# Near-key attention products on 128 rows with zero-filled values, and two steps moved ahead

## The chip, the cores and the metric

The kernel runs on one core of a Trainium2 chip. The metric is the device time of one execution in microseconds (us); the median over several runs is given. A core has five engines with queues of their own: TensorE (PE, the matrix products), VectorE (DVE), ScalarE (ACT), GpSimd (POOL) and SyncE (SP, which issues the DMAs here). They wait for each other by semaphores.

## The reference

Input `x` is 4 sequences of 1024 tokens with 256 channels, in float32. It is layer-normalised, and the output is `x + attention(xn) + ffn(xn)`. The attention is RWKV-6: five token-shifted mixes of `xn`, whose mixing weights come from a small low-rank network, give the decay, the keys, the values, the receptance (here: queries) and a gate; then, for each of 4 heads of 64 channels, a scan over the tokens:

```
def step(S, inp):
    ri, ki, vi, di = inp
    kv = ki[:, None] * vi[None, :]
    y = ri @ (S + uh[:, None] * kv)
    S = di[:, None] * S + kv
    return (S, y)
```

`y` is normalised for each head, multiplied by the gate and projected. The feed-forward part has a gate and an up matrix (704 x 256) and a down matrix (256 x 704); weights and activations are rounded to FP4 in blocks of 16 along the contraction, each block with its own scale: `fp4_linear(silu(fp4_linear(xn, w_gate)) * fp4_linear(xn, w_up), w_down)`.

## The kernel before

The tokens are worked through in 8 chunks of 128 (`step` 0 to 7), with the 4 sequences side by side. For each chunk the scan is replaced by products: a chunk has 16 units (4 sequences x 4 heads, `u`), and in each unit the weights between queries and keys of the chunk are built level by level. At level n (0 to 6) the queries in the odd blocks of 2^n tokens meet the keys in the even blocks beside them (`level`, L386), and between levels queries and keys are rescaled by products of decays (`rescale` on DVE, L1070; `last_queries`, L1082, for the last level). The results are kept in two tiles of SBUF: `near` (128 keys x 16 units x 64 queries) takes levels 0 to 5, that is, keys and queries within the same half of the chunk, where partitions 0 to 63 hold the lower half's keys and 64 to 127 the upper half's. `far` (same shape) serves the queries of the upper half: its partitions 64 to 127 are a copy of the upper half of `near`, and 0 to 63 take level 6, the lower keys. `keep_level` on DVE writes levels 0 to 3 into `near`, `keep_block` on ACT levels 4 and 5, and `keep_far` on ACT (L689) fills `far`.

`recurrence` on PE (L453) waits for the last rescale (`s_up`) and then adds into PSUM tile `pair[0]`: first queries x `state` (L461), which is what earlier chunks left; then, once `keep_far` is through, the transposes of the next chunk's normalised input (`head_transposes`, L310); then, for each of 8 pairs of head and sequence (`hb`) and each head `q` of the pair, one product for the lower 64 queries (L470: the lower 64 keys in `near` times the values `vv`) and one for the upper 64 (L471: all 128 keys in `far` times `vv`). That makes 32 products a chunk; a float32 product is two instructions on PE, so 64. The two write the lower and the upper 64 partitions of the same PSUM columns. `vv` holds the values, 128 tokens x 16 units x 64, and is copied out of PSUM by ACT (L835).

Every engine has one list of work in a fixed order, written out in its `front`, `levels` and `finish`. The feed-forward work of a chunk (8 units `u` of gate and up products, 4 rows `b` of down products) is laid between the attention's steps; rows 1 to 3 run over into the next chunk's `front`. Around the change the lists read:

- PE: `level` 5, `gate` 3, `level` 6, `up` 3, `recurrence`, `hidden_transposes` 0 (L376), transposes of the keys (L483), gate and up of unit 4, `down` 0 (L383), the new state's products (L492), `hidden_transposes` 1, which waits for `add_down` 0 (`s_fo`), the low-rank products (L501).
- DVE: `rescale` 5, `row_normalise` 0 (L918), the product of unit 3 (`ffn_product`, L1023), `last_queries` (L1087), `ffn_round` 0 (L922, L924), `ffn_scale` 1, `ffn_round` 1; then in `front`: `y_bonus` (L1125), `shift_mix` (L995), `y_stats` (L1133), the product of unit 4, `add_down` 0 (L1057), `add_state`.
- ACT: `keep_block` 5, silu of unit 3 (L733), absolute values of hidden row 0 (`hidden_abs`, L741), `keep_far` (L692, L696), `last_keys` (L706), `head_xnt` (L654, L656), absolute values of row 1; then in `front` the copy of transposed row 0, the state's decay (L781).
- POOL: scaling of row 0 (`scale_hidden`, L1321), `shift` (L1303), scaling of row 1.

Of the kernel before, what the change touches and what calls it, by code (L numbers as in the profile page):

```python
# [26 lines left out]
P = 128  # L27
# [4 lines left out]
HS = 64  # L32
# [9 lines left out]
KEPT = 3  # L42
# [58 lines left out]
def before(step, n=1):  # L101

    return step * n
# [13 lines left out]
def build(nc, x, vecs, w_lora, b_lora, td_a, td_b, w_proj, w_gu, w_dn, ident, masks, head_ones, out):  # L117
    with ExitStack() as ctx:
        def sb(name, shape, dt=F32):
            return ctx.enter_context(nc.sbuf_tensor(name, shape, dt))  # L120
# [44 lines left out]
        bon = sb("bon", [P, B, H])  # L165
        near = sb("near", [P, UNITS, HS])
        far = sb("far", [P, UNITS, HS])
        ktok = sb("ktok", [P, HALVES * B, P])
        state = sb("state", [P, HALVES * B, P])
        yy = sb("yy", [P, B, C])  # L170
# [132 lines left out]
        def _(pe):  # L303
# [149 lines left out]
            def recurrence(step, more=True):  # L453

                pe.wait_ge(s_up, through(step, 7))
                pe.wait_ge(s_keep, before(step, KEPT) + 2)
                if later(step):
                    pe.wait_ge(s_state, before(step))
                for hb in range(HBS):
                    for t in (slice(0, HS), slice(HS, L)):  # L460
                        pe.matmul(pair[0][t, hb * P:(hb + 1) * P], rr[:, hb, t], state[:, hb, :], start=(hb % 4 == 0), stop=False)  # L461
                pe.wait_ge(s_keep, through(step, KEPT))
                if more:
                    head_transposes(step + 1)
                for hb in range(HBS):
                    h, b = hb // B, hb % B
                    to, n = pair[0][:, hb * P:(hb + 1) * P], b * HALVES + h
                    for q in range(2):
                        u = q * HBS + hb
                        pe.matmul(to[0:HS, q * HS:(q + 1) * HS], near[0:HS, u, :], vv[0:HS, n, q], start=False, stop=(hb % 4 == 3 and q == 1))  # L470
                        mm = pe.matmul(to[HS:L, q * HS:(q + 1) * HS], far[:, u, :], vv[:, n, q], start=False, stop=(hb % 4 == 3 and q == 1))  # L471
                mm.then_inc(s_ymm, 1)

# [173 lines left out]
        def _(act):  # L647
# [27 lines left out]
            def keep_block(step, n):  # L675
# [10 lines left out]
                        ins.then_inc(act_own, act_did.one())  # L686
                ins.then_inc(s_keep, 1)

            def keep_far(step):  # L689

                act.wait_ge(s_keep, before(step, KEPT) + 2)
                act.copy(far[HS:P], near[HS:P]).then_inc(act_own, act_did.one())  # L692
                act.wait_ge(s_lev, through(step, 7))
                for c in range(2):
                    src = pair[1][c * HS:(c + 1) * HS].rearrange("p (q i c) -> p q i c", q=2, c=HS)[:, :, 0:HBS // 2, :]
                    ins = act.copy(far[0:HS].rearrange("p (q i c) t -> p q i c t", q=2, c=2)[:, :, :, c, :], src)  # L696
                    if c == 0:
                        ins.then_inc(act_own, act_did.one())
                ins.then_inc(s_keep, 1)
# [71 lines left out]
            def front(step, tail=True):  # L771
                prev = step - 1
                if tail:

                    hidden(prev, 0)
                    act.wait_ge(s_ymm, through(prev))
                    if later(prev):
                        act.wait_ge(s_state, before(prev))
                    for hb in range(HBS):
                        at = DT_AT[L] + hb  # L780
                        ins = act.mul(state[:, hb, :], state[:, hb, :], dt[:, at:at + 1])  # L781
                        if hb < HBS - 1:
                            ins.then_inc(act_own, act_did.one())
                    ins.then_inc(s_sdec, 1)
                    act.wait_ge(s_tk, through(prev))
                    if later(prev):
                        act.wait_ge(s_kv, before(prev))
                    act.copy(ktok[:], pair[1][:].rearrange("p (n i) -> p n i", i=P)).then_inc(s_ktok, 1)
                    silu(prev, 4)
                    hidden(prev, 1)  # L790
                act.wait_ge(s_lora, through(step))
                if later(step):
                    act.wait_ge(s_miu, before(step, 5))
                act.activation(lh[:, 0:2], both(pair[0][:]), ACT.Tanh).then_inc(act_own, act_did.one())
                act.activation(lh[HS:P, 2], pair[0][0:HS, 0:N], ACT.Tanh).then_inc(s_lh, 1)
                if tail:
                    silu(prev, 5)
                act.wait_ge(s_tda, through(step))
                if later(step):
                    act.wait_ge(s_wmm, before(step))  # L800
                act.activation(tdh[:], pair[0][:, 0:N // 2], ACT.Tanh).then_inc(s_tdh, 1)
                if tail:
                    hidden_abs(prev, 2)
                act.wait_ge(s_kmm, through(step))
                if later(step):
                    act.wait_ge(s_tk, before(step))
                act.copy(kk[:], pair[0][:].rearrange("p (n t) -> p n t", t=L)).then_inc(s_k, 1)
                act.wait_ge(s_wmm, through(step))
                if later(step):
                    act.wait_ge(s_state, before(step))  # L810
                    act.wait_ge(s_up, before(step, 7))
                    act.wait_ge(s_dec, before(step))
                for h in range(HALVES):
                    act.activation(ee[:, h, :].rearrange("p (t n) -> p t n", t=2), pair[1][:].rearrange("p (t h n) -> p h t n", t=2, h=HALVES)[:, h], ACT.Exp,
                                   bias=vec[:, TD_MIU + h:TD_MIU + h + 1]).then_inc(act_own, act_did.one())
                if tail:
                    hidden(prev, 2)
                act.wait_ge(act_own, act_did.total())
                act.activation(dt[:, 0:HBS * L], ee[:].rearrange("p h n -> p (h n)"), ACT.Exp, scale=-1.0).then_inc(s_dec, 1)
                if not tail:  # L820
                    head_abs(step)
                    weight_copy(0)
                    weight_copy(1)
                if tail:
                    affine(prev)
                    head_abs(step)
                    silu(prev, 6)
                    if step + 1 < CHUNKS:
                        head_xn(step + 1)
                act.wait_ge(s_vmm, through(step))  # L830
                if later(step):
                    act.wait_ge(s_kv, before(step))
                    act.wait_ge(s_ymm, before(step))
                    act.wait_ge(s_vb, before(step))
                act.copy(vv[:], pair[0][:].rearrange("p (n q j) -> p n q j", q=2, j=HS)).then_inc(s_v, 1)  # L835
                if not tail:
                    weight_copy(2)
                if tail:
                    silu(prev, 7)
                else:  # L840
                    head_xn(step + 1)
                act.wait_ge(s_rmm, through(step))
                if later(step):
                    act.wait_ge(s_ymm, before(step))
                act.copy(rr[:], pair[1][:].rearrange("p (n t) -> p n t", t=L)).then_inc(s_r, 1)
                if tail:
                    hidden_abs(prev, 3)
                act.wait_ge(s_gmm, through(step))
                if later(step):
                    act.wait_ge(s_z, before(step))  # L850
                act.activation(gg[:], both(pair[0][:]), ACT.Silu).then_inc(s_g, 1)
                head_xqt(step)
                if tail:
                    hidden(prev, 3)
# [14 lines left out]
            def levels(step, more=True, tail=True):  # L869
# [2 lines left out]
                keep_block(step, 4)  # L872
                silu(step, 2)
                keep_block(step, 5)
                silu(step, 3)
                hidden_abs(step, 0)
                keep_far(step)
# [28 lines left out]
        def _(v):  # L906
# [127 lines left out]
            def row_normalise(step, b):  # L1034
                v.wait_ge(dve_own, dve_did.total())
                normalise(row_blocks(b), row_blocks(b), hsc[:, b % 2, 1, :], 6.0 * BELOW).then_inc(s_hnorm, 1)
# [200 lines left out]
            def levels(step, tail=True):  # L1237
# [17 lines left out]
                ffn_product(step, 2)  # L1255
                rescale(step, 5)
                row_normalise(step, 0)
                ffn_product(step, 3)
                last_queries(step)
                ffn_round(step, 0)  # L1260
                ffn_scale(step, 1)
                ffn_round(step, 1)
# [23 lines left out]
        def _(pool):  # L1286
# [107 lines left out]
            pool.memset(hv[:, :, :, BLOCK:BLOCK + 1], FLOOR)  # L1394
            pool.memset(xnt[:, :, 0:1], 0.0)
            pool.memset(state[:], 0.0)
            pool.memset(near[:], 0.0).then_inc(s_pinit, 1)
            pool.wait_ge(s_pinit, 1)
            head_rstd(0)
# [54 lines left out]
```

## Time and profile before

| | |
|---|---|
| time, 3 runs | 796.16, 798.94, 798.96 us; median 798.94 |
| the profiled execution | 799.46 us; span from first to last instruction 797.7 us |
| mean granted clock of PE | 0.932 of full speed |
| L470, near products, 256 instructions | 64*64, 64x64, mean 274 ns |
| L471, far products, 256 instructions | 128*64, 128x64, mean 280 ns |
| L492, state products, 224 instructions | 128*64, 128x64, mean 225 ns |

The mean of one instruction isn't what it costs: PE overlaps its instructions, so the cost of a group is the distance between starts in the timeline. A form such as 128*64 128x64 gives the piece of the array (rows*columns) and the operand that moves through it (partitions x elements). A busy engine may still be waiting inside an instruction, and idle time of an engine that nobody waits for costs nothing.

### The profile page before, as it was taken

To read this page: it belongs to the slowest core of one execution; us is meant where nothing else is said; L and a number is where in the kernel's file an instruction comes from. 1 tells how busy PE (TensorE), PEld (TensorE's weight loads), DVE (VectorE), ACT (ScalarE), POOL (GpSimd) and SP (SyncE) were. 2 spreads that over 40 slices of the span, in tenths; PEclk is the share of its full clock that TensorE was granted. 3 is DMA by queue.
4 is the path that set the end of the run, shared out by engine and by line. 5 is a ranking of instruction groups with operands and counts; after the bars stand their busy time and mean duration, and the time that the engine had idled before them with its cause. 6 is when DMAs were issued, how large, how long until landed. Compare 5 with 4: busy or idle time off the path is not lost. (4 is left out here: it accounts for less than half of the span.)

```text
span 797.7 us, 16469 instructions
## 1 busy us (share of the span) xinstructions
PE 708.9 (89%) x7002; PEld 521.7 (65%) x7002; DVE 567.6 (71%) x925; ACT 299.1 (37%) x540; POOL 274.0 (34%) x165
## 2 busy tenths in 40 slices
PE   0395679999999999999999999999999999999976
PEld 0142668578776677568766777568757777568755
DVE  1799755887679776887678775878678774877534
ACT  1133053343436252442436253543526253523211
POOL 1465203631254214531264224431263123440230
PEclk9987687999899998999899998999899998999789
DMA  6200000000000000000000100000000000000000
GB/s 204 94 0 1 2 2 1 1 27 29 2 0 1 28 29 1 1 27 30 2 0 1 29 29 1 1 27 29 2 0 1 2 29 1 1 1 29 1 1 26
DMA packets 14088, 13.80 MB, mean 17 GB/s; under 512 B 2048, under 2 KB 13760, under 8 KB 14016
## 3 DMA queue, kind: packets, MB, share of 16 engines
q1 hardware_dynamic: 14016, 12.76, 5.0%
q8 instruction: 55, 0.90, 0.5%
q14 instruction: 17, 0.14, 0.1%
HBM read 8.56 MB, written 4.19 MB: 16 GB/s over the span
## 5 line engine op out<-in xcount | busy, mean ns | idle before, releaser
L1315 POOL TENSOR_TENSOR xx<-xx,xnt 128x1024 f32<-128x1024 f32 x32 | 80.6, 2519 | 87.1 <-DVE xx L1008 87.1
L383 PE MATMUL ft<-wdn,raw 128*128 128x256 f32 (+1 forms) x384 | 99.2, 402 | 3.5 <-ACT raw L754 3.5
L1321 POOL TENSOR_TENSOR raw<-hv,hsc 128x704 f32<-128x704 f32 x32 | 44.3, 1385 | 159.1 <-DVE hv L924 159.1
L350 PE MATMUL gu<-wgu_hi,xqt_hi 128*128 128x352 f32 x256 | 94.3, 368 | 4.2 <-DVE hv L1023 4.2
L341 PE MATMUL pair<-xx,wproj 128*128 128x512 f32 x192 | 89.4, 616 | 3.5 <-POOL xx L1315 3.5
L383 PEld LDWEIGHTS ft<-wdn,raw 128*128 128x128 f32 (+1 forms) x384 | 70.7, 195 | 27.8 <-issue 16.0
L350 PE MATMUL gu<-wgu_lo,xqt_hi 128*128 128x352 f32 x256 | 84.2, 329 | 0.0
L350 PE MATMUL gu<-wgu_hi,xqt_lo 128*128 128x352 f32 x256 | 83.8, 327 | 0.0
L1080 DVE TENSOR_TENSOR rk_all<-rk_all,dt 128x1024 f32<-128x1024 f32 x48 | 58.9, 1226 | 25.3 <-PE pair L419 25.0
L753 ACT COPY raw<-ft 128x640 f32<-128x640 f32 x32 | 22.2, 692 | 139.9 <-PE ft L376 139.9
L733 ACT ACTIVATE sg<-gu 128x352 f32<-128x352 f32 x64 | 29.6, 463 | 113.6 <-PE gu L350 112.2
L1023 DVE TENSOR_TENSOR hv<-gu,sg 128x352 f32<-128x352 f32 x64 | 33.3, 520 | 54.1 <-ACT sg L733 27.2
L341 PEld LDWEIGHTS pair<-xx,wproj 128*128 128x128 f32 x192 | 36.9, 198 | 51.4 <-issue 51.4
L419 PE MATMUL pair<-rk_all 64*64 64x32 f32 x3072 | 56.5, 223 | 13.7 <-DVE ee L1167 9.2
L419 PEld LDWEIGHTS pair<-rk_all 64*64 64x64 f32 x3072 | 51.0, 138 | 24.1 <-issue 18.8
L350 PEld LDWEIGHTS gu<-wgu_hi,xqt_hi 128*128 128x128 f32 x256 | 50.0, 195 | 13.8 <-issue 7.5
L1008 DVE SCALAR_TENSOR_TENSOR xx<-pair,vec,dxt 128x512 f32<-128x512 f32 x80 | 55.4, 742 | 2.1 <-PE pair L330 1.9
L350 PEld LDWEIGHTS gu<-wgu_lo,xqt_hi 128*128 128x128 f32 x256 | 49.9, 195 | 1.7 <-issue 1.7
L350 PEld LDWEIGHTS gu<-wgu_hi,xqt_lo 128*128 128x128 f32 x256 | 49.6, 194 | 0.0
L922 DVE SCALAR_TENSOR_TENSOR hv<-hmg,hv 128x704 f32<-128x704 bf16 x32 | 36.0, 1126 | 18.0 <-ACT hmg L741 18.0
L471 PE MATMUL pair<-vv,far 128*64 128x64 f32 x256 | 48.7, 280 | 0.0
L1335 POOL TENSOR_TENSOR gns<-gns,expo 128x16 f32<-128x16 f32 x8 | 23.3, 2910 | 73.2 <-DVE gns L959 73.2
(146 smaller groups left out, 1347.6 us busy)
## 6 DMA issues: line engine op xcount, KB each, us to landing
xl<-in_x SPq DMA_DIRECT2D x8, 512.0 KB, 3.8
out<-raw SPq DMA_DIRECT2D x8, 512.0 KB, 2.8
raw<-in_w_gu SPq DMA_DIRECT2D x1, 1408.0 KB, 10.1
wproj<-in_w_proj SPq DMA_DIRECT2D x1, 1280.0 KB, 7.0
raw<-in_w_dn SPq DMA_DIRECT2D x1, 704.0 KB, 10.1
wblora<-in_b_lora SPq DMA_DIRECT2D x10, 32.0 KB, 1.9
walora<-in_w_lora SPq DMA_DIRECT2D x1, 160.0 KB, 3.1
wtdb<-in_td_b SPq DMA_DIRECT2D x2, 64.0 KB, 2.2
```

The source lines that it names most:

```text
L341: mm = pe.matmul(to[:, h * N:(h + 1) * N], wproj[:, w, k, h * P:(h + 1) * P], xx[:, f, k, :], start=(k == 0), stop=(k == HALVES - 1))
L350: mm = pe.matmul(gu[:, part * 512:part * 512 + HI], xs[:, k, b * L:(b + 1) * L], ws[:, k, c0:c0 + HI], start=(n == 0), stop=(n == len(term ...
L383: mm = pe.matmul(dn, hxt[0:w, t, :], wdn[0:w, t, :], start=(t == 0), stop=(t == KT - 1))
L419: mm = pe.matmul(to[half, c0:c0 + HS // 2].rearrange("p (n m) -> p n m", m=m), kk[rows, hb, half], odd, start=True, stop=True)
L471: mm = pe.matmul(to[HS:L, q * HS:(q + 1) * HS], far[:, u, :], vv[:, n, q], start=False, stop=(hb % 4 == 3 and q == 1))
L733: act.activation(sg[:, u % 2, :], gu[:, 0:HI], ACT.Silu).then_inc(s_sg, 1)
L922: v.scalar_tensor_tensor(blocks, binade, FLAT, blocks, ALU.max, ALU.add).then_inc(dve_own, dve_did.one())
L1008: ins = v.scalar_tensor_tensor(xx[:, f, h, :], src[:, h * N:(h + 1) * N], lam, dxt[:, h, :], ALU.add, ALU.mult)
L1023: v.tensor_tensor(hidden_blocks(u), blocked(gu[:, 512:512 + HI]), blocked(sg[:, u % 2, :]), ALU.mult).then_inc(s_hm, 1)
L1080: v.tensor_tensor(odd_even, odd_even, bcast(over, m), ALU.mult).then_inc(s_up, 1)
L1315: pool.tensor_tensor(x3, x3, xnt0, ALU.add).then_inc(s_xx, 1)
L1321: pool.tensor_tensor(blocked(hx[:, b % 2, :]), row_blocks(b), bcast(hsc[:, b % 2, 0, :], BLOCK), ALU.mult).then_inc(s_hx, 1)
```

## The change

Three edits. First, a tile `vlow` (128 x 8 x 2 x 64) is cleared once by POOL at the start; in each chunk ACT copies the values of the lower 64 tokens into its partitions 0 to 63, ahead of the copy into `vv`, and partitions 64 to 127 stay zero. The product for the lower queries then takes all 128 partitions of `near` and of `vlow`; the upper keys meet zeros. Second, the copy of the upper keys from `near` into `far` leaves `keep_far` and becomes `keep_upper`, which ACT runs right behind `keep_block` 5. Third, DVE runs `last_queries` ahead of the product of unit 3.

```diff
+        vlow = sb("vlow", [P, HBS, 2, HS])
...
-                        pe.matmul(to[0:HS, q * HS:(q + 1) * HS], near[0:HS, u, :], vv[0:HS, n, q], start=False, stop=(hb % 4 == 3 and q == 1))
+                        pe.matmul(to[0:HS, q * HS:(q + 1) * HS], near[:, u, :], vlow[:, n, q], start=False, stop=(hb % 4 == 3 and q == 1))
                         mm = pe.matmul(to[HS:L, q * HS:(q + 1) * HS], far[:, u, :], vv[:, n, q], start=False, stop=(hb % 4 == 3 and q == 1))
...
+            def keep_upper(step):
+
+                act.wait_ge(s_keep, before(step, KEPT) + 2)
+                if later(step):
+                    act.wait_ge(s_ymm, before(step))
+                act.copy(far[HS:P], near[HS:P]).then_inc(act_own, act_did.one())
+
             def keep_far(step):
 
-                act.wait_ge(s_keep, before(step, KEPT) + 2)
-                act.copy(far[HS:P], near[HS:P]).then_inc(act_own, act_did.one())
                 act.wait_ge(s_lev, through(step, 7))
...
+                act.copy(vlow[0:HS], pair[0][0:HS].rearrange("p (n q j) -> p n q j", q=2, j=HS)).then_inc(act_own, act_did.one())
                 act.copy(vv[:], pair[0][:].rearrange("p (n q j) -> p n q j", q=2, j=HS)).then_inc(s_v, 1)
...
                 keep_block(step, 5)
+                keep_upper(step)
                 silu(step, 3)
                 hidden_abs(step, 0)
                 keep_far(step)
...
                 row_normalise(step, 0)
+                last_queries(step)
                 ffn_product(step, 3)
-                last_queries(step)
                 ffn_round(step, 0)
...
+            pool.memset(vlow[:], 0.0)
             pool.memset(near[:], 0.0).then_inc(s_pinit, 1)
```

## Rows read from the trace of the kernel before

**Rows 1.** The page, busy time: us, share of the span, instructions of an engine.

```profile
PE 708.9 (89%) x7002; PEld 521.7 (65%) x7002; DVE 567.6 (71%) x925; ACT 299.1 (37%) x540; POOL 274.0 (34%) x165
```

**Rows 2.** Timeline of PE: start us, us, engine line op out<-in xcount [idle <-releaser].

```profile
202.93 0.69 PE L409 MATMUL pair<-rk_all 64*64 64x64 f32 x30
...
206.05 1.97 PE L461 MATMUL pair<-state,rk_all 128*64 128x128 f32 x32 [1.27 <-DVE rk_all L1087]
...
208.97 0.33 PE L470 MATMUL pair<-vv,near 64*64 64x64 f32 x2
209.23 0.33 PE L471 MATMUL pair<-vv,far 128*64 128x64 f32 x2
...
218.57 1.54 PE L376 MATMUL ft<-consts,raw 128*128 128x128 f32 x6
...
226.40 1.15 PE L492 MATMUL pair<-vv,ktok 128*64 128x64 f32 x32
227.48 0.88 PE L376 MATMUL ft<-consts,raw 128*128 128x128 f32 x6
```

**Rows 3.** Waits of PE: us in total, times, longest us.

```profile
PE pair L461 <- DVE rk_all L1087: 8.9, 7, 1.3
```

**Rows 4.** Stretches: us, busy us (x) of PE, PEld, DVE, ACT, POOL, granted clock.

```profile
218.64:221.58 2.94, 2.94 (x15) 2.90 (x15) 2.91 (x7) 1.43 (x5) 0.00 (x0) 0.50 0.00 0
...
757.50:760.80 3.30, 1.75 (x10) 1.12 (x10) 0.42 (x1) 0.85 (x2) 3.30 (x2) 1.00 0.00 0
760.90:764.20 3.30, 3.30 (x9) 2.68 (x8) 0.00 (x0) 0.00 (x0) 1.89 (x1) 0.50 0.02 5
245.50:248.80 3.30, 2.15 (x18) 1.91 (x17) 3.20 (x5) 2.66 (x5) 1.38 (x1) 1.00 0.00 0
```

**Rows 5.** Timeline of DVE, the same chunk.

```profile
205.32 0.68 DVE L1087 TENSOR_TENSOR rk_all<-rk_all,dt 128x512 f32<-128x512 f32 x1
...
211.05 2.00 DVE L922 SCALAR_TENSOR_TENSOR hv<-hmg,hv 128x704 f32<-128x704 bf16 x1 [1.10 <-ACT hmg L741]
...
218.67 1.23 DVE L1125 TENSOR_TENSOR yy<-pair,raw 128x1024 f32<-128x1024 f32 x1 [4.70 <-PE pair L471]
219.81 1.41 DVE L995 SCALAR_TENSOR_TENSOR xmt<-dxt,vec,xnt 128x512 f32<-128x512 f32 x2
...
224.63 0.53 DVE L1023 TENSOR_TENSOR hv<-gu,sg 128x352 f32<-128x352 f32 x1 [0.26 <-ACT sg L733]
...
226.51 0.42 DVE L1057 TENSOR_TENSOR xl<-ft,xl 128x256 f32<-128x256 f32 x1 [1.35 <-PE ft L383]
```

**Rows 6.** Timeline of ACT, the same chunk.

```profile
203.34 0.79 ACT L741 ACTIVATE hmg<-hv 128x704 bf16<-128x704 f32 x1 [0.34 <-DVE hv L918]
204.15 1.04 ACT L692 COPY far<-near 64x1024 f32<-64x1024 f32 x1
...
206.43 2.03 ACT L706 ACTIVATE rk_all<-rk_all,dt 128x64 f32<-128x64 f32 x8
...
209.32 1.01 ACT L656 COPY xnt<-pair 128x1024 f32<-128x1024 f32 x1
210.22 0.79 ACT L741 ACTIVATE hmg<-hv 128x704 bf16<-128x704 f32 x1
```

**Rows 7.** Timelines of ACT and PE around the copy of the values.

```profile
257.61 1.01 ACT L835 COPY vv<-pair 128x1024 f32<-128x1024 f32 x1 [1.59 <-PE pair L559]
...
260.95 1.13 PE L330 MATMUL pair<-lh,wblora 32*128 32x512 f32 x4
```

**Rows 8.** Timeline of POOL, the start and the same chunk.

```profile
1.83 0.95 POOL L1397 MEMSET near<- 128x1024 f32 x1
...
210.41 1.89 POOL L1303 TENSOR_TENSOR dxt<-xnt 128x1024 f32<-128x1024 f32 x1 [1.21 <-ACT xnt L656]
```

**Rows 9.** Timelines of DVE and PE in the last chunk.

```profile
744.17 0.89 DVE L924 SCALAR_TENSOR_TENSOR hv<-hmg,hv 128x704 f32<-128x704 bf16 x1
...
758.79 0.85 PE L376 MATMUL ft<-consts,raw 128*128 128x128 f32 x6 [0.61 <-DVE xl L1057]
```

## The prediction

> **What bounds the kernel now.** I read the busy shares first: TensorE (PE) is busy for 89% of a span of 797.7 us and no other engine comes near [rows 1], so time is won where PE gets shorter or stops waiting. The timeline of PE comes second, over one chunk of the steady part; there are eight chunks. Three things stand out behind the last level (L409). PE stands idle for 1.27 us ahead of the recurrence, released by the last query rescale on DVE (L1087) [rows 2], and the list of PE's waits has this 7 times, 8.9 us in all [rows 3]. Then come the products with `near` and `far`: 32 products of two passes, 64 instructions, from 208.97 to 218.57 us, 9.60 us in all [rows 2]. A near product starts at 208.97 and the far product at 209.23, so two passes take 0.26 us, 128 ns each. The kernel has another stage of 64-column products, L492, whose operands have the shape of the far ones (128*64, 128x64): 32 instructions lie between 226.40 and 227.48, 34 ns each with the way in counted [rows 2]. Third, the granted clock: it is 0.50 (1.2 of 2.4 GHz) until 221.58, over the dense work behind the near/far section [rows 4]. The profiled execution took 799.46 us, 1.8 more than its span; the median is 798.94. I sum against 799.46 and treat the 0.5 between them as nothing.
>
> **The products on 128 rows.** What sets L470 and L471 apart from L492 is the alternation: near uses a 64*64 piece of the array, far a 128*64 piece. In L492 every product has 128 rows and only the column half alternates, as it will here. By that row the 64 instructions take 64 x 34 = 2.2 us; without the way in it is nearer 29 each, 1.9 us. The upper bound is today's 128 ns (no gain, 9.6 us). Between them lies the case that the two column halves don't overlap, twice L492, about 4 us. I take 1.9, as shapes, passes and alternation are those of L492. PE saves 7.7 us in the section, and the stretch behind it (218.6 to 221.6, 3.0 us at half clock) shrinks by 1.5 if the clock stays up.
>
> The Trainium skill speaks on both sides here. TensorEngine Tiling (Array Packing), section When to Use Tiling, advises splitting the rows in two where the contraction is 64 or less, so that two pieces work at once; by that rule, padding 64 rows with zeros gives half the array away, and what that would cost is the last rival below. The same page's Key Properties say that a change of tiling mode drains the engine; by that rule the sum is the 1.9 us above. The rows show no other product beside a near product today, so the half that is given away is not in use.
>
> **The rescale moved ahead.** `last_queries` needs only the last level, which ends at 202.93 + 0.69 = 203.62 [rows 2]; DVE has just ended its normalising pass, since ACT was released by it at 203.34 [rows 6]. So the rescale (0.68 [rows 5]) runs from 203.7 to 204.4, while PE does the up half of unit 3 until 206.05 - 1.27 = 204.78. The recurrence can start there: 1.27 us, in seven chunks (in step 0 weight copies hold it). The product of unit 3, which now follows the rescale on DVE, waits for the same up half, so it isn't later, and the rounding behind it comes 0.6 earlier. Bounds: 0 to 1.27; I take the latter. The next gate is `keep_far` on ACT.
>
> **The upper-key copy moved ahead.** L692 (1.04 us) goes from behind the last silu and the absolute values to the place ahead of both. Today it starts at 204.15 and ends at 205.19 [rows 6]; afterwards the same three operations end at 204.85, because the 0.34 us that ACT waits for DVE ahead of the absolute values is filled. `keep_far`, which ends at 206.4 today, ends at 206.05. PE wants it at 204.8 + 1.9 = 206.7, behind the recurrence. The silu of unit 3 is 1.04 later and still ahead of the up half that its product waits for. So the move costs nothing; if ACT were over 0.6 us late, PE would wait the excess, at most the copy's 1.04.
>
> **The added copy.** `vlow` takes 64 partitions of 1024 from PSUM on ACT, once a chunk, ahead of `vv`; the nearest row is the `vv` copy itself, 1.01 us from 257.61. With both, `vv` is ready at 259.65, and PE wants it at 260.95 [rows 7], behind the output projection. Hidden, with 1.3 us to spare; queued behind it on ACT is silu 7, whose gate PE starts only at 262.1. Bounds 0.5 to 1.04 a chunk, all covered; uncovered it would be 1.0 a chunk. In step 0 no projection covers it, but DVE has weight parts and statistics to do before it takes the stream that this holds up: 0 to 1.0 once, I take 0. POOL clears one buffer more at the start, 0.95 us by its neighbour [rows 8], while the first statistics wait for their input. No DMA is touched.
>
> **What is late next.** PE alone would come out 7.7 + 1.3 + 1.5 = 10.5 us earlier at the next gate that it can't pass by itself: the transposes of hidden row 1 (at 227.48 now [rows 2]), which wait for `add_down` of row 0 on DVE. That is 217.0. DVE takes `y_bonus` only after rounding row 1, and that waits for ACT's absolute values, which stand behind last_keys (2.03) and the copy of the transposed rows (1.01) [rows 6]. ACT: last_keys from 206.05 to 208.1, the copies to 209.35, absolute values to 210.15, 0.9 earlier than now. POOL's shift (1.89) follows that copy, so it moves to 209.45 to 211.35 [rows 8]. The rounding pass L922 took 2.00 us where it lay beside that shift, and ended 0.75 after it [rows 5, 8]; so it ends at 212.1, the second pass (0.89 [rows 9]) at 213.0, and `y_bonus` starts at 212.9. Today it starts at 218.67, released by the far products, and the product of unit 4 at 224.63 [rows 5]; 0.26 of that was a wait for silu 4, which will be early. So from the start of `y_bonus` to the end of that product and the 0.42 of `add_down` it is 5.7 + 0.5 + 0.4 = 6.6 us: 219.5. I add 0.2, because `shift_mix` will lie beside a POOL operation. PE goes on at 219.7, after an idle wait of 2.7 us: 7.8 us earlier than now, not 10.5. Since DVE sets this, a near/far section of twice the length would cost nothing here. Behind that gate DVE waits for PE again, as it does now.
>
> Steps 0 to 6 give 7 x 7.8 = 54.6. The last chunk has neither shift nor `shift_mix` (1.4 [rows 5]): its rounding ends 0.6 earlier than today's 744.17 + 0.89, at 744.45, and with 5.2 more it is 749.7 against 758.79 now [rows 9], 9.1 less. Sum 63.7: 799.46 - 63.7 = 735.8.
>
> **The clock takes some back.** PE kept its clock through a wait of 1.15 us between 245.5 and 248.8, and lost it behind 757.5 to 760.8, where it stood 0.61 us for DVE and then again for ACT; the 3.3 us behind that ran at 0.50 [rows 4, 9]. The new wait of 2.7 us is worse than either when it falls badly. A fall costs half of 3.3, 1.65 us, of PE work; in seven chunks 0 to 11.6. I take four or five falls, 7.2 us: **743**.
>
> **Rivals.**
> 1. The chain on DVE and ACT is longer than my reckoning: POOL's scaling of row 1 moves beside `y_bonus` and the statistics, and the pass that lay beside POOL took 1.1 us longer than its twin (2.00 against 0.89). Two more such losses are 2.2 x 7 = 15: 758. For: three engines at once there, where today DVE stands idle. Against: POOL's part beside it is 1.4 us, less than the shift.
> 2. The wait doesn't show: 10.5 us a chunk for seven chunks and 9 in the last, no fall: 717. Against: the order on DVE is fixed in the code.
> 3. The spacing isn't the alternation (both column halves adding into one PSUM bank, say) and stays at 128 ns: only the rescale's 1.27 x 7 = 9 is won, 790. Against: the recurrence L461 also writes both halves of a bank, 32 instructions in 1.9 us, 60 each at twice the columns [rows 2].
> 4. Slower: near loses its half array and takes two slots where it had one, 32 passes x 128 ns = 4.1 us more a chunk, less 1.27: 2.8 x 8 = 22, 821. It decides once the section is longer than 9.60 + 1.27, 170 ns a pass. Against: L492.
>
> **How the numbers follow.** Forecast 0.72 (735 to 751 by itself), rival 1 0.13, rival 2 0.05, rival 3 0.06, rival 4 0.04. The range of 730 to 759 takes in the forecast, both bounds of the clock and rival 1. Faster by over 0.5% (4 us, about what a measurement of this kernel can tell from no change) is the forecast and the first three rivals, less a little in case rival 3's gain is lost too: 0.95; within 0.5% 0.02; slower 0.03.
>
> **What would show it.** In the profile after: L470 and L471 both 128*64, 64 instructions in 1.9 to 2.3 us; no wait of PE for L1087; a new wait of 2 to 3 us at L376 for `add_down` in each chunk; `y_bonus` with no idle time ahead of it; half clock gone from the near/far section and found, in some chunks, behind the new wait. I am wrong if the passes stay near 128 ns, if the wait at L376 is absent or over 5 us, or if PE starts to wait for `vv` or `keep_far`.

## The result and the profile after

The changed kernel takes 741.43 us (median of 4 runs, 740.13 to 745.63) against 797.71 for the kernel before beside it; the ratio is 0.9304, 95% interval 0.926 to 0.9349. The forecast was 743, with a range of 730 to 759. The profiled execution has a span of 740.6 us.

The page of the changed kernel, busy time of the engines, against [rows 1]:

```profile
span 740.6 us, 16485 instructions
PE 641.1 (87%) x7002; PEld 473.6 (64%) x7002; DVE 579.1 (78%) x925; ACT 304.7 (41%) x548; POOL 275.8 (37%) x166
```

PE has lost 68 us of busy time with the same number of instructions, and its share fell: part of what it won, it now waits. All line numbers behind the new tile move by one or more: L470, L471, L461, L376, L492 are now L471, L472, L462, L377, L493. The timeline of PE over the chunk that answers to [rows 2]:

```profile
195.64 0.69 PE L410 MATMUL pair<-rk_all 64*64 64x64 f32 x30
...
197.42 1.97 PE L462 MATMUL pair<-state,rk_all 128*64 128x128 f32 x32
199.32 1.09 PE L311 MATMUL pair<-consts,xn 128*128 128x128 f32 x8
200.34 0.27 PE L471 MATMUL pair<-vlow,near 128*64 128x64 f32 x1
200.35 0.27 PE L472 MATMUL pair<-vv,far 128*64 128x64 f32 x1
200.45 0.22 PE L471 MATMUL pair<-vlow,near 128*64 128x64 f32 x1
...
202.36 0.87 PE L377 MATMUL ft<-consts,raw 128*128 128x128 f32 x6
...
208.75 1.15 PE L493 MATMUL pair<-vv,ktok 128*64 128x64 f32 x32
212.25 1.38 PE L377 MATMUL ft<-consts,raw 128*128 128x128 f32 x6 [2.35 <-DVE xl L1065]
```

Three readings. The recurrence L462 has no idle time ahead of it. A far pass now starts 0.01 us behind a near pass, and all 64 lie between 200.34 and 202.36: 2.0 us instead of 9.6. And ahead of the last row stands a wait of 2.35 us that the kernel before didn't have, for `add_down` on DVE. The list of PE's waits has it first (us in total, times, longest), where [rows 3] had the rescale; the rescale is gone from the list:

```profile
PE ft L377 <- DVE xl L1065: 20.5, 9, 3.1
```

DVE over the same stretch, against [rows 5]:

```profile
202.92 1.64 DVE L930 SCALAR_TENSOR_TENSOR hv<-hmg,hv 128x704 f32<-128x704 bf16 x1 [0.86 <-ACT hmg L747]
204.60 0.89 DVE L932 SCALAR_TENSOR_TENSOR hv<-hmg,hv 128x704 f32<-128x704 bf16 x1
205.41 1.22 DVE L1133 TENSOR_TENSOR yy<-pair,raw 128x1024 f32<-128x1024 f32 x1
206.54 1.63 DVE L1003 SCALAR_TENSOR_TENSOR xmt<-dxt,vec,xnt 128x512 f32<-128x512 f32 x2
208.09 2.11 DVE L1141 BATCH_NORM_STATS2 gnst<-yy 128x6 f32<-128x64 f32 x16
...
211.25 0.53 DVE L1031 TENSOR_TENSOR hv<-gu,sg 128x352 f32<-128x352 f32 x1
211.69 0.41 DVE L1065 TENSOR_TENSOR xl<-ft,xl 128x256 f32<-128x256 f32 x1
```

`y_bonus` (L1133) follows the rounding without a gap; the products it needs were through 3.0 us earlier. From there to `add_down` DVE has no pause. The clock (stretches as in [rows 4]):

```profile
200.30:202.40 2.10, 2.10 (x67) 1.99 (x65) 1.70 (x3) 1.71 (x5) 1.58 (x2) 1.00 0.00 0
212.45:215.70 3.25, 3.25 (x9) 1.93 (x8) 3.15 (x7) 0.85 (x2) 3.25 (x2) 0.50 0.01 3
215.90:219.00 3.10, 3.10 (x12) 1.90 (x11) 2.64 (x7) 0.75 (x1) 2.46 (x3) 1.00 0.00 0
```

The near/far section runs at full clock, and half clock (1.2 GHz) has moved behind the new wait. In this execution it stands there in each of the seven chunks that have a follower.

One measure is used below for all versions: the time from the start of one chunk's recurrence on PE to the next. It was 88.6 to 89.0 us in the steady chunks before (the six from the second recurrence on; mean 88.74) and is 81.9 to 82.3 now (mean 82.09). For the other versions the value of most of their steady chunks is given; the last one or two are up to 0.8 us longer.

### The profile page after: what moved, and what is told of

It is laid out like the page before. It is cut to its first block and busy times, and to the rows that moved or that the text cites. A ratio compares the mean times of both kernels' runs of the same rounds, so it can differ in the third digit from the quotient of the medians.

```text
span 740.6 us, 16485 instructions
## 1 busy us (share of the span) xinstructions
PE 641.1 (87%) x7002; PEld 473.6 (64%) x7002; DVE 579.1 (78%) x925; ACT 304.7 (41%) x548; POOL 275.8 (37%) x166
## 5 line engine op out<-in xcount | busy, mean ns | idle before, releaser
L384 PE MATMUL ft<-wdn,raw 128*128 128x256 f32 (+1 forms) x384 | 97.4, 396 | 4.0 <-ACT raw L760 4.0
L384 PEld LDWEIGHTS ft<-wdn,raw 128*128 128x128 f32 (+1 forms) x384 | 69.5, 192 | 27.7 <-issue 15.9
L377 PE MATMUL ft<-consts,raw 128*128 128x128 f32 x192 | 31.8, 308 | 28.7 <-DVE xl L1065 20.5
L351 PEld LDWEIGHTS gu<-wgu_lo,xqt_hi 128*128 128x128 f32 x256 | 49.8, 194 | 1.7 <-issue 1.7
L1397 POOL TENSOR_TENSOR raw<-vv,bon 128x1024 f32<-128x1024 f32 x8 | 15.2, 1904 | 95.5 <-DVE rk_all L1088 95.5
L930 DVE SCALAR_TENSOR_TENSOR hv<-hmg,hv 128x704 f32<-128x704 bf16 x32 | 33.9, 1058 | 15.3 <-ACT hmg L747 15.3
```

Source lines behind the costliest of these rows:

```text
L351: mm = pe.matmul(gu[:, part * 512:part * 512 + HI], xs[:, k, b * L:(b + 1) * L], ws[:, k, c0:c0 + HI], start=(n == 0), stop=(n == len(term ...
L377: tr = pe.transpose(ft[0:w, t * P:(t + 1) * P], hx[:, b % 2, t * P:t * P + w], ident_sb)
L384: mm = pe.matmul(dn, hxt[0:w, t, :], wdn[0:w, t, :], start=(t == 0), stop=(t == KT - 1))
L930: v.scalar_tensor_tensor(blocks, binade, FLAT, blocks, ALU.max, ALU.add).then_inc(dve_own, dve_did.one())
```

## The experiments

Each was timed beside the kernel before; ratios are to it.

**The products alone** (743.21 us, ratio 0.9322, interval 0.9291 to 0.9354).

```diff
-                last_queries(step)
                 ffn_product(step, 3)
+                last_queries(step)
...
-                keep_upper(step)
                 silu(step, 3)
                 hidden_abs(step, 0)
+                keep_upper(step)
                 keep_far(step)
```

> Only the products on 128 rows with the added copy; the last rescale and the upper-key copy stand where they stood before. Theory A (the gain is the near/far section, whose alternation of 64-row and 128-row pieces cost 128 ns a pass): section 1.9 us, the 1.27 us wait for the rescale back in seven chunks, y_bonus about 0.9 us later than in the changed kernel, so 0.9 to 1.3 us a chunk lost of it: 747 to 751 us. Theory B (the moves did a large part by letting the recurrence start early): 765 or more.

Nearly everything is there without the moves; 743 is even better than expected. PE's timeline has both waits; the last row is the stretch behind the second:

```profile
199.46 1.97 PE L462 MATMUL pair<-state,rk_all 128*64 128x128 f32 x32 [1.27 <-DVE rk_all L1095]
...
214.15 0.85 PE L377 MATMUL ft<-consts,raw 128*128 128x128 f32 x6 [2.21 <-DVE xl L1065]
214.20:217.40 3.20, 3.20 (x12) 1.78 (x13) 3.10 (x7) 0.85 (x2) 3.20 (x2) 1.00 0.01 3
```

and yet a chunk lasts 81.83 us, not longer than in the changed kernel, because here the clock stays at 1.00 through the steady chunks. The loss that I expected, 0.9 to 1.3 us a chunk, is there all the same: counted from the end of the last level, PE goes on after 17.12 us here and after 15.92 in the changed kernel. The clock makes up for it in the total.

**The moves alone** (795.38 us, ratio 0.9974, interval 0.9956 to 0.9992). The diff is the changed kernel with `near[0:HS, u, :], vv[0:HS, n, q]` back in the product and without `vlow`.

> Only the two moves; the near products are on 64 rows as before, no added tile. Theory A: the section stays at 9.6 us and 1.27 us a chunk are won: 787 to 792 us. Theory B: clearly below 780.

Theory B falls, but theory A's number is missed as well: 1.9 us were won against the 797.23 beside it, not 9. The wait for the rescale has left the list of waits; what came in its place shows in the stretches:

```profile
205.50:207.80 2.30, 2.30 (x20) 1.71 (x18) 1.44 (x2) 0.91 (x2) 2.00 (x1) 1.00 0.00 0
208.00:218.00 10.00, 10.00 (x51) 7.86 (x50) 4.20 (x9) 1.39 (x5) 1.39 (x1) 0.50 0.01 2
```

Half clock lasts for 10 us of the chunk here, where it was 6.8 before (214.8 to 221.6; over 208 to 218 the kernel before has a mean of 0.84). The wait of 1.27 us ahead of the recurrence is gone, but the section behind it runs longer at half clock and takes 10.8 us (204.23 to 215.03) instead of 9.6: the wait that was removed was given back.

**64 rows, but grouped** (732.14 us, ratio 0.9176, interval 0.9146 to 0.9206; the moves are kept, no zero-filled tile). `near_far` issues the far product, or the near product on `near[0:HS, u, :]` and `vv[0:HS, n, q]`; `group` is HBS, 8, so there is one turn.

```diff
-                for hb in range(HBS):
-                    for q in range(2):
-                        pe.matmul(to[0:HS, q * HS:(q + 1) * HS], near[:, u, :], vlow[:, n, q], ...)
-                        mm = pe.matmul(to[HS:L, q * HS:(q + 1) * HS], far[:, u, :], vv[:, n, q], ...)
+                for g in range(0, HBS, group):
+                    for upper in (False, True):
+                        for hb in range(g, g + group):
+                            for q in range(2):
+                                mm = near_far(hb, q, upper)
```

> The two moves, no zero-filled tile: the 16 near products stay on 64 rows, but run all together, and the 16 far products after them, so the piece of the array changes once instead of 31 times within the section. Theory A (the change of piece costs): 64 passes of about 54 ns, section 3.4 to 3.8 us, PE then waits about 0.8 us for DVE instead of 2.35, the clock may stay up, total 729 to 742 us. Theory C (the gain needs 128 rows and both column halves at once): passes stay over 100 ns, section over 6.5 us, total 760 or more.

Theory A holds. The timeline of PE:

```profile
198.49 2.08 PE L471 MATMUL pair<-vv,near 64*64 64x64 f32 x32
200.49 2.08 PE L470 MATMUL pair<-vv,far 128*64 128x64 f32 x32
202.50 0.87 PE L376 MATMUL ft<-consts,raw 128*128 128x128 f32 x6
...
210.40 0.85 PE L376 MATMUL ft<-consts,raw 128*128 128x128 f32 x6 [0.36 <-DVE xl L1070]
```

The same 64 instructions, with the same shapes as before, take 4.0 us once the piece of the array changes only once. So neither 128 rows nor the zeros are needed to be rid of the spacing. The section is twice as long as in the changed kernel, and the kernel is 9 us faster: DVE decides where PE goes on, the wait is down to 0.36 us, and the clock stays up. A chunk takes 80.63 us.

**Turns of four** (733.59 us, ratio 0.9183, interval 0.9161 to 0.9205): the same with `group` at 2.

> 64-row near products and 128-row far products in turns of four, so 7 changes of piece within the section where the kernel before has 31 and the grouped version 1. Theory A with one price for each change: (8.2 - 4.0) / 30 = 0.14 us, so 4.0 + 6 x 0.14 = 4.85 us; the section still ends before DVE's chain would let PE go on, or 0.5 us behind: 730 to 736 us. Rival (the slow spacing comes with the 64-row piece as such, not with the change): it can't be, unless the section is over 6.5 us.

```profile
198.79 0.68 PE L471 MATMUL pair<-vv,near 64*64 64x64 f32 x8
199.39 0.68 PE L470 MATMUL pair<-vv,far 128*64 128x64 f32 x8
200.00 0.67 PE L471 MATMUL pair<-vv,near 64*64 64x64 f32 x8
...
203.03 0.68 PE L470 MATMUL pair<-vv,far 128*64 128x64 f32 x8
203.64 0.55 PE L376 MATMUL ft<-consts,raw 128*128 128x128 f32 x3
```

From 198.79 to 203.64 it is 4.85 us, as worked out from one price per change: 31 changes 8.2 us (64 passes at 128 ns), 7 changes 4.85, 1 change 4.0. A change of piece costs 0.14 us here. In this version PE doesn't wait for `add_down` in the steady chunks, and a chunk takes 81.07 us, 0.44 more than with one turn: at 4.85 us the section itself decides again where PE goes on.

**128 rows, grouped** (736.56 us, ratio 0.9211, interval 0.9167 to 0.9254): `group` at 8 again, with `near[:, u, :], vlow[:, n, q]`.

> The changed kernel (128 rows, zero-filled tile), but all 16 near products run first and all 16 far products after them, so the column halves no longer alternate. Theory A (128 rows alone only avoid the change of piece; the alternating halves lie beside each other and halve the section once more): 62 ns a pass as in the grouped 64-row version, section 4.0 us, and since DVE's chain decides behind it, 729 to 734 us. Rival (the section's 1.9 us comes from the 128 rows, whatever the order): section 1.9 to 2.1 us and about 741 us.

The section takes 3.7 us (198.10 to 201.80), close to the 4.0 of the grouped 64 rows, so 128 rows by themselves give only the absence of the change; the step from 3.7 to 2.0 comes from near and far passes lying beside each other in the two column halves. A chunk takes 80.63 us as in the grouped 64 rows; the median is a few us above what I expected. In the profiled execution all of that lies in the last chunk, from the last recurrence to the end: 57.2 us against 49.8, with 24 us of half clock against 7. The code of that stretch is the same but for the section, so between these versions I don't read differences of a few us.

**The wait filled** (732.77 us, ratio 0.9182, interval 0.9149 to 0.9215).

```diff
-                    for hb in range(HBS):
+                    for hb in [hb for _ in range(3) for hb in range(HBS)]:
                         h, b = hb // B, hb % B
                         for q in range(2):
                             own = slice(q * HS, (q + 1) * HS)
```

> The changed kernel, with the 32 instructions of the new state's products (L493) issued three times over, each time writing the same result: 2.2 us of added work a chunk on PE, which lies in its 2.35 us wait. Theory D (the idle wait lets the clock fall, and that costs 1.65 us in each of seven chunks): no half-clock stretch in the steady chunks, 728 to 733 us, faster with more work. Rival (the clock falls there for another reason, or the wait costs nothing beyond itself): 741 us or more.

```profile
208.43 3.02 PE L493 MATMUL pair<-vv,ktok 128*64 128x64 f32 x96
211.95 0.85 PE L377 MATMUL ft<-consts,raw 128*128 128x128 f32 x6 [0.50 <-DVE xl L1065]
```

and the stretch behind it:

```profile
212.00:215.20 3.20, 3.20 (x12) 1.77 (x13) 3.10 (x7) 0.85 (x2) 3.20 (x2) 1.00 0.01 3
```

Theory D holds: 2 us of useless work in each of seven chunks make the kernel 9 us faster. PE goes on where it did, because DVE decides that, but at full clock. A chunk takes 80.63 us instead of 82.09, so the clock cost 1.46 us a chunk. Beside it, the products alone show what the two moves are worth where the clock stays up in both: 81.83 - 80.63 = 1.20 us a chunk.

**DVE's order** (738.49 us, ratio 0.9256, interval 0.9231 to 0.9281).

```diff
-                y_stats(prev)
                 ffn_product(prev, 4)
                 add_down(prev, 0)
+                y_stats(prev)
                 add_state(prev)
```

> The changed kernel with one reorder on DVE: the product of unit 4 and add_down of row 0 run ahead of y_stats, which takes 3.2 us. Theory A (the new wait of PE, 2.35 us a chunk, is the DVE chain, and it also lets the clock fall): the wait goes, no half-clock stretch behind it, 2.35 + 1.65 us in seven chunks and about 3 in the last: 710 to 716 us. Rival: y_stats 1 us later makes POOL's normalisation late for PE's transposes, or something else is due at the same gate: 730 to 741 us.

The wait at the hidden transposes is gone, as theory A said, and the total fell by 3 to 4 us, not 28. The wait came back two stages later. The first row is from the list of PE's waits, the second from the timeline of DVE:

```profile
PE pair L526 <- POOL xx L1316: 18.8, 8, 6.5
```

```profile
215.90 1.76 DVE L962 TENSOR_SCALAR lns<-lns 128x4 f32<-128x4 f32 x1
...
217.76 1.88 DVE L965 SCALAR_TENSOR_TENSOR lns<-lns 128x4 f32<-128x4 f32 x1
```

POOL's normalisation starts 1.1 us later and lies beside DVE's small statistics of the next chunk, where two operations on 128x4 that take 0.17 us elsewhere took 1.8 each. That is so in the changed kernel too (1.30 and 1.80), but there PE comes later. Counted from the start of the recurrence, PE reaches the next mixing products (L331) 4.1 us earlier here than in the changed kernel, while the product of unit 5, the stream behind it and POOL's addition come only 0.9 to 1.3 earlier; PE waited 1.95 us in this chunk, with half clock behind it. The rival was right in kind (late on POOL), at another place than it named.

**Unit 6 ahead** (733.53 us, ratio 0.9181, interval 0.9141 to 0.922): in the grouped 64-row version, `gate_up(prev, 6)` ahead of `hidden_transposes(prev, 2)`.

> The grouped 64-row version, and PE runs the gate and up products of unit 6 ahead of the transposes of hidden row 2, for which it stands idle 1.15 us in seven chunks (waiting for POOL's scaling). Theory: that wait is covered, 7 x 1.15 = 8 us less than the 732 of the grouped version: 722 to 727 us. Rival: ACT's copy of the transposed row comes 2 us later and holds up the decays behind it on ACT's queue, PE waits for those instead: 730 to 735 us.

The time is the rival's, by another wait than it named: the 1.15 us wait for POOL is covered, but now the down products, and not the decays, wait for ACT, 0.94 us for its copy of the transposed row, which had been hidden by the work moved away (list of PE's waits):

```profile
PE ft L383 <- ACT raw L766: 10.1, 9, 2.6
```

**The last comparison** ran three versions side by side: the changed kernel again, the grouped 64 rows again, and the grouped 64 rows with the gate products of unit 6 ahead of the transposes and its up products behind.

```diff
-                    hidden_transposes(prev, 2)
-                    gate_up(prev, 6)
+                    gate(prev, 6)
+                    hidden_transposes(prev, 2)
+                    up(6)
                     down(prev, 2)
```

> The changed kernel once more, beside the two versions below: 740 to 746 us, above the grouped 64-row version by 8 to 12 us if the fall of the clock in each chunk is what sets them apart; within 3 us of it if the earlier difference was one of chips.

> The grouped 64-row version once more: 730 to 734 us by theory A and D; over 738 if the earlier difference was one of chips.

> The grouped 64-row version; PE runs the gate products of unit 6 ahead of the transposes of hidden row 2 and the up products behind them, so that 1.0 us of work covers the wait for POOL and 1.0 us the wait for ACT's copy. Theory: 1.1 us a chunk, 7 times: 722 to 726 us. Rival (the next chunk's decays on ACT come late, or the clock falls somewhere else): 729 to 734 us.

| | median, us | ratio | 95% interval | a steady chunk, median, us |
|---|---|---|---|---|
| changed kernel | 742.67 | 0.9312 | 0.9275 to 0.9348 | 82.2 |
| grouped 64 rows | 732.38 | 0.9171 | 0.9133 to 0.9209 | 80.6 |
| and unit 6 split | 728.13 | 0.9119 | 0.9083 to 0.9155 | 79.9 |

The grouped version beats the changed kernel by 10 us on one chip, with intervals apart. The split covers the wait for POOL down to 0.19 us and leaves none for ACT; it won 0.7 us a chunk, not 1.1, and I did not trace the rest. At 728 it is the fastest version here, though 2 to 6 us above what I expected, between the theory and the rival.

The second measurement of the changed kernel shows one thing more. Its profiled execution has the wait in all seven chunks, 2.21 us in the first and 2.36 or 2.37 in the others, but half clock behind only six of them. The last two of the seven, wait and stretch behind it:

```profile
541.20 1.51 PE L377 MATMUL ft<-consts,raw 128*128 128x128 f32 x6 [2.36 <-DVE xl L1065]
541.25:543.85 2.60, 2.60 (x8) 1.89 (x9) 2.50 (x7) 0.85 (x2) 2.60 (x2) 0.50 0.00 0
...
623.42 0.84 PE L377 MATMUL ft<-consts,raw 128*128 128x128 f32 x6 [2.37 <-DVE xl L1065]
623.45:626.05 2.60, 2.60 (x11) 1.61 (x12) 1.11 (x2) 0.85 (x2) 2.60 (x2) 1.00 0.01 3
```

The chunk without the fall takes 80.97 us, the other five steady ones 82.17 on average: within one kernel, a fall costs 1.2 us.

## Why the prediction came out

**The section** was taken at 1.9 us, by L492; it measured 2.0. The cause given, the alternation of pieces, is shown by two other orders of the same instructions (8.2 us at full clock, 4.85 and 4.0). That the column halves lie beside each other is shown by the starts 0.01 us apart, and by the 3.7 us of the grouped 128 rows, where they don't alternate.

**The rescale.** The recurrence starts 1.09 us behind the last level's end instead of 2.43, as reckoned. With the copy moved ahead it is worth 1.20 us a chunk where the clock stays up. The totals hide that, and the products alone are as fast within 2 us, since the changed kernel pays about as much for the clock. What the rescale and the copy bear each was not measured. Priced by itself, in rival 3, the rescale was wrong: 790 was given for it and 795 measured, because I left out that the section would then run longer at half clock.

**The two copies on ACT** cost nothing that shows: the grouped versions take 80.63 us a chunk with the copy into `vlow` (128 rows) and without it (64 rows). PE waits for neither `keep_far` nor, in the steady chunks, for `vv`; the rows that answer to [rows 7]:

```profile
244.04 1.01 ACT L841 COPY vlow<-pair 64x1024 f32<-64x1024 f32 x1 [1.59 <-PE pair L560]
244.95 1.01 ACT L842 COPY vv<-pair 128x1024 f32<-128x1024 f32 x1
```

`vv` is ready at 246.0 and PE wants it at 247.4. In step 0 the wait for it grew from 1.1 to 2.0 us, and the first recurrence still starts at 113.8 (113.7 before).

**What is late next.** Counted from the end of the last level, `y_bonus` was reckoned 9.3 us behind and came 9.1 behind; PE was to go on after 16.1 and did after 15.9; the wait was to be 2.7 and was 2.35. The chain ahead of `y_bonus` was reckoned through ACT, but ACT stood a little for DVE's normalising pass, so the two were nearly level:

```profile
202.10 0.79 ACT L747 ACTIVATE hmg<-hv 128x704 bf16<-128x704 f32 x1 [0.36 <-DVE hv L926]
```

That a section twice as long would cost nothing is shown by the grouped version; at 4.85 us it costs 0.44 a chunk. Without the clock the gain a chunk was put at 7.8; the filled version, where the same chain decides and the clock stays up, has 88.74 - 80.63 = 8.1.

**The clock** is the term that was mis-sized. I took four or five falls in seven chunks, 7.2 us; in the profiled execution it fell in all seven, at 1.46 each, 10.2 us (in that of the second measurement in six). From the spans, 797.7 - 740.6 = 57.1 us is made of 8.8 from the first recurrence to the second, 6 x 6.65 for the steady chunks, 8.6 in the last (9.1 forecast), less 0.1 at the start. The forecast had 63.7 - 7.2 = 56.5. That the two agree so closely is luck: the falls were 3.0 us too few, and against that, counted without the falls, the six steady chunks won 0.3 each more than the forecast and the first won 8.8 + 1.46 = 10.2 instead of 7.8. The prediction took the first chunk like the others; before, the clock granted there was 0.91 on average, against 0.96 in the chunk behind it (now 0.96 and 0.98).

Rival 1 didn't come (beside POOL's scaling `y_bonus` took 1.22 us, as before, and `shift_mix` 1.63 instead of 1.41, the 0.2 allowed); rival 2's free passage is refuted by the wait; rivals 3 and 4 by the section.

Left open: what decides whether the clock falls behind this wait. That it doesn't fall where the wait is filled is shown, and in the grouped versions, with 0.68 us of it or less, it stayed up in all steady chunks. Between waits of 2.2 and 2.4 us the length doesn't tell. One of 2.37 left the clock up once in the second measurement; those of 2.21 in the products alone leave it up in every steady chunk; and yet in the first chunk of that same version one of 2.22 had half clock behind it:

```profile
130.63 1.18 PE L377 MATMUL ft<-consts,raw 128*128 128x128 f32 x6 [2.22 <-DVE xl L1065]
131.05:134.25 3.20, 3.20 (x8) 1.61 (x7) 3.10 (x7) 0.85 (x2) 3.20 (x2) 0.50 0.00 0
```

The moment at which the wait comes is a candidate; no run here varies it by itself.

## What to carry to other kernels

Look for neighbouring products that use different pieces of the array, and put like with like before padding one of them: the order alone took the section from 9.6 us (8.2 at full clock) to 4.0, at no cost in memory or copies. When a stage gets much shorter, work out which other engine's chain reaches the next gate last; beyond that point shortening gives nothing, and here it took something, as the clock fell behind the idle time in most chunks. A removed wait is worth what the stages behind it make of it, so price it with the clock of the stretch that it moves.

## What the runs showed of the hardware that I had not expected

PE lost its clock behind a wait of 2.2 to 2.4 us in 13 of 14 chunks of two executions, and kept it when that wait was filled with repeated products: more work, 9 us less time. Operations of 0.17 us on DVE took up to 1.88 us beside POOL's normalisation. And the clock's falls at the end of the program differ from version to version: the last chunk took 47.9 us in the turns of four and 57.2 in the grouped 128 rows, though the section of the latter is 1.2 us shorter.
